# Attention's first steps moved among the last gated-unit tile, and the first stage's rows scattered into a copy of x in DRAM

## The edit

- Stage 1: x is copied in DRAM into `x_sum` (four transfers from ScalarE's queue). Each slot's result is scattered from SBUF into `x_sum` by a GpSimd indirect DMA with addition, where SyncE stored it in `slot_out`. The row indices (`target`) come from one more column block in an existing product: a slot's row goes to its token's row, and an empty place of a slot to a spare row past x.
- Stage 2: SyncE loads the 16 tiles of x from `x_sum` by plain transfers, once all scatters have landed; GpSimd's gathers with addition and the loads of x during stage 1 are gone. Each tile's mean and variance are aggregated as it leaves.
- Stage 3 is in the same block as stages 1 and 2. Its keys and probabilities lie over buffers of stage 2's intermediate. Scores of step 0 stand ahead of the down product of tile 14; scores of steps 1 and 2 stand around the turns of tile 15, ahead of its down product; the first maximum and exponentials stand among the last tile's work on VectorE and ScalarE. The loads of stage 4's first weights wait for stage 2's last product.

```diff
--- before.py
+++ after.py
...
-    slot_out = nc.dram_tensor("slot_out", [SLOTS * P, D], F32, kind="Internal").ap()
+    x_sum = nc.dram_tensor("x_sum", [T + SLOTS * P, D], F32, kind="Internal").ap()
...
-        place = ExitStack()
-        whole = [place.enter_context(nc.sbuf_tensor("ARENA", [P, ARENA_COLS], F32))]
+        whole = [st.enter_context(nc.sbuf_tensor("ARENA", [P, ARENA_COLS], F32))]
...
-                def store_y(j):
-                    sp.wait_ge(y_out, j + 1)
-                    sp.dma_start(slot_out_v[:, j, :], ysb[:, j % 2, :]).then_inc(y_stored[j % 2], 16)
...
-                    if 1 <= j <= 8:
-                        need(sp, c_turned, NT)
-                        sp.dma_start(X[:, 2 * j - 2:2 * j, :], x_v[:, 2 * j - 2:2 * j, :]).then_inc(x_in, 16)
-                    if j:
-                        store_y(j - 1)
-                store_y(SLOTS - 1)
+
+                sp.wait_ge(y_stored[0], 16 * ((SLOTS + 1) // 2))
+                sp.wait_ge(y_stored[1], 16 * (SLOTS // 2))
+                for i in range(NT):
+                    need(sp, yg_in[i % 4], 16 * (i // 4))
+                    sp.dma_start(X[:, i, :], x_sum_v[:, i, :]).then_inc(yg_in[i % 4], 16)
+
+                sp.wait_ge(iy_ready, 2 * NT - 2)
+                for i in range(4):
+                    sp.dma_start(keys4[:, i, :], ctx_v[:, i, :]).then_inc(k_in[i], 16)
+                sp.wait_ge(gu_done, 4 * NT)
+                sp.wait_ge(down_done, NT)
+                for t in range(2):
+                    load_pair(sp, t)
+                for i in range(4, NT):
+                    sp.wait_ge(s_done, CH * (i - 3))
+                    sp.dma_start(keys4[:, i % 4, :], ctx_v[:, i, :]).then_inc(k_in[i % 4], 16)
...
+                def scatter(j):
+                    if j == 0:
+                        pool.wait_ge(target_ready, 1)
+                        pool.wait_ge(x_in, 64)
+                    pool.wait_ge(y_out, j + 1)
+                    pool.indirect_dma_start(x_sum, bass.IndirectOffsetOnAxis(ap=target[:, j:j + 1], axis=0),
+                                            ysb[:, j % 2, :], None, compute_op=ALU.add).then_inc(y_stored[j % 2], 16)
+
                 for j in range(SLOTS):
                     if j in TILED:
                         normal(tile_at(j) + 1)
+                    if j:
+                        scatter(j - 1)
                     if j + 3 < SLOTS:
                         deviation(j + 3)
                     if j + HR < SLOTS:
                         gather(j + HR)
                 for n in REST[1:]:
                     normal(n)
+                scatter(SLOTS - 1)
...
-                def gather_x(i):
-
-                    need(pool, yg_in[i % 4], 16 * (i // 4))
-                    pool.indirect_dma_start(X[:, i, :], None, slot_out, bass.IndirectOffsetOnAxis(ap=slot[:, i:i + 1], axis=0),
-                                            compute_op=ALU.add).then_inc(yg_in[i % 4], 16)
-
-                pool.wait_ge(x_in, 16 * 8)
-                pool.wait_ge(y_stored[0], 16 * ((SLOTS + 1) // 2))
-                pool.wait_ge(y_stored[1], 16 * (SLOTS // 2))
-                for i in range(4):
-                    gather_x(i)
                 deviation_x(0, 1)
                 deviation_x(1, 1)
-                gather_x(4)
                 normal_h(0)
                 back_h(0, 0)
                 deviation_x(2, 2)
-                gather_x(5)
                 normal_h(1)
...
+                def query_deviations(g):
+
+                    tiles = slice(4 * g, 4 * g + 4)
+                    pool.wait_ge(x2_ready, 4 * g + 4)
+                    own.link(pool.tensor_scalar(rstd[:, tiles], mv[:, tiles, 1], EPS, None, ALU.add))
+                    own.link(pool.tensor_tensor(rstd[:, tiles], rstd[:, tiles],
+                                                neg_half[:, 0:1].to_broadcast([P, 4]), ALU.pow))
+                    pool.tensor_scalar(rstd[:, tiles], rstd[:, tiles], SCALE, None, ALU.mult).then_inc(rstd2_ready, 1)
+
                 for i in range(NT + 1):
                     step(i, i % 2)
-                    if i + 6 < NT:
-                        gather_x(i + 6)
-
+                    if i == 12:
+                        query_deviations(0)
+
+                for s in range(STEPS4):
+                    if s in (28, 44, 60):
+                        row_deviations(pool, own, s // 16 - 1)
+                    pool.wait_ge(rec_ready, s + 1)
+                    for h in range(2):
+                        last = pool.tensor_tensor(prob[s % 4][:, h, :], prob[s % 4][:, h, :],
+                                                  rec[:, s % 4, h:h + 1].to_broadcast([P, D]), ALU.mult)
+                    last.then_inc(p_ready, 1)
+                    if s == 0:
+                        pool.memset(zero2, 0.0).then_inc(zero2_set, 1)
+                    if s in (4, 7, 10):
+                        query_deviations((s - 1) // 3)
...
+                own.link(dve.tensor_tensor(pads[:, 1, :], pads[:, 0, :], bank(3)[:, 2 * SLOTS:3 * SLOTS], ALU.mult))
+                own.link(dve.tensor_tensor(pads[:, 0, :], pads[:, 0, :], pads[:, 1, :], ALU.subtract))
+                dve.tensor_tensor(target, pads[:, 0, :], token, ALU.add).then_inc(target_ready, 1)
...
-                    dve.bn_stats(stats[:, i, :], X[:, i, :]).then_inc(x2_ready, 1)
+                    own.link(dve.bn_stats(stats[:, i, :], X[:, i, :]))
+                    last = dve.bn_aggr(mv[:, i, :], stats[:, i, :])
+                    last.then_inc(x2_ready, 1)
...
+                def queries(i):
+                    dve.wait_ge(rstd2_ready, i // 4 + 1)
+                    need(dve, s_done, CH * (i - 1))
+                    dve.tensor_scalar(qn[:, i % 2, :], X[:, i, :], mv[:, i, 0:1], rstd[:, i:i + 1],
+                                      ALU.subtract, ALU.mult).then_inc(q_ready, 1)
...
                     if live(i, -2):
                         leave(i - 2)
+                    if i == NT - 1:
+                        queries(0)
                     if live(i, AHEAD):
                         enter(i + AHEAD)
                     if live(i, 0):
                         measure_i(i, 0, par)
                         product_i(i, 2, par)
+                    if i == NT - 1:
+                        largest(0)
...
-                for i in range(NT + 2):
+                for i in range(NT):
                     step(i, i % 2)
+
+                for s in range(STEPS4 + 8):
+                    i, c = s // CH, s % CH
+                    if 1 <= s <= STEPS4:
+                        inverse(s - 1)
+                    if s < STEPS4:
+                        if c == 1 and i + 1 < NT:
+                            queries(i + 1)
+                        if s:
+                            largest(s)
+                        if s == 0:
+                            cast_i(NT - 1, 1)
+                            leave(NT - 2)
+                        if s == 3:
+                            leave(NT - 1)
+                    if 3 <= s < STEPS4 + 3:
+                        pt1(s - 3)
+                    if c == 3 and i >= 2 and i - 2 < NT:
+                        leave_v(i - 2)
+                    if c == 0 and i >= 3 and i - 3 < NT:
+                        measured(i - 3)
+                    if c == 1 and i >= 3 and i - 3 < NT:
+                        spread_of(i - 3)
+                measured(NT - 1)
+                spread_of(NT - 1)
...
+                def scores(s):
+                    i, c = s // CH, s % CH
+                    if c == 0:
+                        pe.wait_ge(k_in[i % 4], 16 * (i // 4) + 16)
+                        pe.wait_ge(q_ready, i + 1)
+                    if s == 0:
+                        pe.wait_ge(gsil_ready, 4 * NT)
+                    if s == 1:
+                        pe.wait_ge(inter_ready, 4 * NT)
+                    need(pe, e_ready, s - 1)
+                    for h in range(2):
+                        rows_h = slice(h * DH, h * DH + DH)
+                        last = pe.matmul(bank(2 * (s % 2) + h), qn[rows_h, i % 2, c * P:(c + 1) * P], keys4[rows_h, i % 4, :],
+                                         start=True, stop=True)
+                    last.then_inc(s_done, 1)
+
+                def turn_p(s):
+                    pe.wait_ge(p_ready, s + 1)
+                    for h, out_before in enumerate((pt0_out, pt1_out)):
+                        need(pe, out_before, s)
+                        if s == 0:
+                            pe.wait_ge(it_out, 2 * NT - 1)
+                        for k in range(KD):
+                            last = pe.transpose(bank(4 + h)[:, k * P:(k + 1) * P], prob[s % 4][:, h, k * P:(k + 1) * P], ident[:, :])
+                        last.then_inc(p_turned, 1)
...
+                    if i == NT - 1:
+                        scores(0)
                     if live(i, -1):
                         down(i - 1)
 
                 turn_q(0, 0)
```

(200 more changed lines are left out.)

156 lines of the change are left out of this document (2 added, 154 removed).

## The computation

```python
def _L0_xattn_ref(hidden_states, token_ids, Wg, Wu, Wd):      # stage 1: one of 4 experts per token
    expert_ids = jnp.minimum(tid // tokens_per_expert, E - 1)
    for e in range(E):
        g = jax.nn.silu(jnp.einsum('bsd,fd->bsf', hidden_states, Wg[e]))
        u = jnp.einsum('bsd,fd->bsf', hidden_states, Wu[e])
        y = jnp.einsum('bsf,df->bsd', g * u, Wd[e])
        out = jnp.where((expert_ids == e)[..., None], y, out)

def _L0_ffn_ref(x, w_gate, w_up, w_down):                     # stage 2: gated unit, block-quantized
    gate = _mx_linear(x, w_gate)
    up = _mx_linear(x, w_up)
    inter = jax.nn.silu(gate) * up
    return _mx_linear(inter, w_down)

def _L1_xattn_ref(q, k, v, gamma):                            # stage 3: attention over the feature axis
    qk = jnp.einsum('bhdq,bhdl->bhql', qh, kh) * scale
    sm = jax.nn.softmax(qk, axis=-1)
    ret = jnp.einsum('bhql,bhdl->bhdq', sm, vh)
    return gamma * ret

x = x + jnp.tanh(g_xattn[0]) * _L0_xattn_ref(_layernorm(x), itok, ctx, ctx, ctx)
x = x + jnp.tanh(g_ffn[0]) * _L0_ffn_ref(_layernorm(x), w_gate, w_up, w_down)
x = x + jnp.tanh(g_xattn[1]) * _L1_xattn_ref(_layernorm(x), ctx, ctx, gamma)
x = x + jnp.tanh(g_ffn[1]) * _L1_ffn_ref(_layernorm(x), ...)  # stage 4: 64 routed experts and a shared one
```

## The kernel as it stood

| what | value |
|---|---|
| time, median of 3 runs | 1103.11 us (1102.46 to 1104.67) |
| profiled execution, its own time | 1105.25 us |
| profiled execution, span | 1103.5 us |
| TensorE matmul busy | 978.7 us, 89% of the span |
| VectorE, GpSimd, ScalarE busy | 672.1 (61%), 641.9 (58%), 401.2 us (36%) |
| granted TensorE clock, mean | 0.956 of full speed |
| stage 1 and the start | to about 204 us |
| stage 2 | about 204 to 442.9 us |
| stage 3 | from 442.9 us on |

### One profiled run, no edit

The page is one execution under the profiler, slowest core; times in us unless marked ns, Lnnn a source line. Parts: engine busy times, 40 slices in busy tenths (PEclk is TensorE's granted clock), DMA queues, the critical chain, the costliest instruction groups (busy, mean ns, idle before and its releaser), DMA issues. The chain is left out here.

```text
span 1103.5 us, 13632 instructions
## 1 busy us (share of the span) xinstructions
PE 978.7 (89%) x4378; PEld 475.3 (43%) x4400; DVE 672.1 (61%) x1238; ACT 401.2 (36%) x797; POOL 641.9 (58%) x554
## 2 busy tenths in 40 slices
PE   5999999388888897699999998998999999999960
PEld 4455554134444443344444454333555555555530
DVE  7888998677888884577777776893222222222220
ACT  4444544233444342566666643222211111111100
POOL 4666663778999885676767730336354544554530
PEclk9999999699999998899999989998999999999995
DMA  7556331401111000600005122138999999999547
GB/s 260 160 173 208 121 130 65 67 10 20 20 20 20 10 2 1 224 25 20 20 20 184 60 78 75 58 124 277 330 345 343 343 343 347 342 341 343 123 57 152
DMA packets 65171, 161.71 MB, mean 147 GB/s; under 512 B 9888, under 2 KB 10032, under 8 KB 64592
## 3 DMA queue, kind: packets, MB, share of 16 engines
q1 hardware_dynamic: 49488, 120.74, 30.9%
q0 software_dynamic: 15616, 40.12, 16.4%
HBM read 129.54 MB, written 35.48 MB: 150 GB/s over the span
## 5 line engine op out<-in xcount | busy, mean ns | idle before, releaser
L1080 POOL TENSOR_TENSOR ARENA<-ARENA 128x512 f32<-128x512 f32 x128 | 133.6, 1065 | 59.6 <-DVE ARENA L1106 59.6
L803 PE MATMUL PS<-SLAB,ARENA 128*128 128x512 bf16 x497 | 116.2, 382 | 8.0 <-DVE ARENA L642 5.3
L1361 POOL DMA_INDIRECT out<-ARENA,idx x32 | 46.0, 1437 | 131.6 <-DVE ARENA L1499 126.8
L1726 ACT ACTIVATE ARENA<-PS 96x192 f32<-96x192 f32 x64 | 20.9, 327 | 228.8 <-PE PS L1619 228.8
L1499 DVE COPY ARENA<-PS 96x512 f32<-96x512 f32 x64 | 41.1, 682 | 93.8 <-PE PS L1638 93.8
L1200 ACT ACTIVATE ARENA<-PS,ARENA 128x512 f32<-128x512 f32 x128 | 86.9, 683 | 22.9 <-DVE ARENA L1100 19.7
L1619 PE MATMUL PS<-SLAB,ARENA 128*96 128x384 f32 x240 | 83.5, 502 | 0.0
L1161 PE MATMUL PS<-ARENA 64*128 64x512 f32 x256 | 75.5, 669 | 8.3 <-DVE ARENA L1094 4.9
L1100 DVE TENSOR_REDUCE ARENA<-PS 128x2 f32<-128x1024 f32 x64 | 78.2, 1221 | 7.3 <-PE PS L1161 7.1
L372 POOL TENSOR_TENSOR XNT<-XNT,ARENA 128x1536 f32<-128x1536 f32 x16 | 45.6, 2848 | 58.6 <-DVE ARENA L545 58.6
L803 PEld LDWEIGHTS PS<-SLAB,ARENA 128*128 128x128 bf16 x512 | 48.9, 98 | 67.1 <-issue 12.5
(11 more groups left out here) (247 smaller groups left out, 1882.2 us busy)
## 6 DMA issues: line engine op xcount, KB each, us to landing
SLAB<-in_L_ffn_w_gate SPq DMA_DIRECT2D x30, 384.0 KB, 19.3
SLAB<-in_L_ffn_w_up SPq DMA_DIRECT2D x30, 384.0 KB, 20.4
X<-in_L_ffn_w_down SPq DMA_DIRECT2D x14, 768.0 KB, 17.5
SLAB<-in_L_ffn_w_down SPq DMA_DIRECT2D x10, 768.0 KB, 17.6
CT<-in_L_ffn_w_gate SPq DMA_DIRECT2D x16, 384.0 KB, 19.3
CT<-in_L_ffn_w_up SPq DMA_DIRECT2D x16, 384.0 KB, 20.5
slot_out<-ARENA SPq DMA_DIRECT2D x19, 256.0 KB, 2.0
X<-in_ctx SPq DMA_DIRECT2D x4, 1024.0 KB, 8.9
```

The lines of the kernel that those rows point to most:

```text
L803: last = pe.matmul(bank(b), QT[:, par, k * P:(k + 1) * P], w[:, k, c * D:(c + 1) * D], start=(k == 0), stop=(k == KD - 1))
L1080: last = pool.tensor_tensor(prob[:, s % 4, h, :], prob[:, s % 4, h, :], rec[:, s % 4, h:h + 1].to_broadcast([P, D]), ALU.mult)
```

## On the chip

Run time stayed within half a per cent, down by 0.25%.

The changed kernel takes 1100.96 us (median of 20 runs, 1097.55 to 1103.35) against 1103.65 us before (median of 20). The ratio is 0.9975, with a 95% interval of 0.9964 to 0.9985: faster by a quarter of a per cent, where 13 us (1.2%) were forecast.

The account below looks back on a forecast made before the run. It took VectorE to set stage 1's end and TensorE to be idle or thinly fed at the second seam, nearly full after. Terms 13 + 5 + 1 - 5 - 1 gave 13 us off: 1090 us, range 1080 to 1103.

Parts of the forecast that it names:

- The gain at the seam of stages 2 and 3: Second seam: score steps fill TensorE's gaps before the last down product, first turn of probabilities near 443; 13 us off.
- The delay that was allowed for in the last down product: Second seam: ScalarE copies the last turned tile behind the second exponentials, so the down product ends 1 us later, near 442.
- The gathers that leave GpSimd in stage 2: Stage 2: ten gathers leave GpSimd, denser TensorE saves about 5 us; gathers gone from the first tile's steps give 1 us.
- The scatters in stage 1: Stage 1: GpSimd gets 19 scatters ahead of a gather that VectorE already waits for at times; costs 5 us.
- The danger that the forecast named: Stage 1: shared GpSimd queue lands gathers 1.5 us later, losing 28 us, about 1113 us; any slower result 0.12.
- The seam of stages 1 and 2: First seam: the last scatter and a plain load of x follow the last weight scaling; costs 1 us against the gathers.

Follow-up runs that it names:

- attention alone: Against the changed kernel: no copy or scatters, results stored in slot_out and gathered with addition as before, stage 3 still in the shared block; 1091.51 us, ratio 0.9878.

## Afterwards

### Why the prediction was wrong: the copy at the start had no price

The forecast was 13 us off, 1090 us; the kernel came out faster by 0.25%, about 2.7 us. The main cause of the gap is one term that the sum left out: the 4 MB copy of x from DRAM to DRAM, issued at 13 us by ScalarE, directly ahead of the first gathers of rows. Put alone into the kernel before it made that kernel 1.04% slower, 11.6 us (1117.3 against 1105.7 us), with the first statistic of gathered rows at 31.7 us instead of 20.3 and the end of stage 1 moved by 12.6 us.

- **The gain at the seam of stages 2 and 3, 13 us.** Right. The time from the last gate product to the first turn of probabilities fell from 32.3 to 19.7 us, by 12.6. With this half of the change alone the kernel took 1091.5 us, 1.22% less than before. The delay that was allowed for in the last down product is there too: ScalarE ran the exponentials of the second step up to 446.4 us and only then the copy that the product's second half needs; from the last gate product to the end of the last down product it took 18.7 us instead of 17.5, where 1 us more was allowed for.
- **The gathers that leave GpSimd in stage 2, 5 us and 1 us for the first tile.** Right in mechanism, too small: stage 2 went from 208.4 to 199.6 us, 8.8 us, and with attention alone, where the gathers stayed, it took 208.7. The forecast took the density behind the gathers, 57.8 us of 63, for the 126 us ahead of it; with no gather at all TensorE holds 58.5 us of 63 in both stretches.
- **The scatters in stage 1, 5 us.** About right: stage 1 ended 16.1 us later, 12.6 with the copy alone, so 3.5 us are left for the scatters. No run has the scatters without the copy, so this is a remainder and not a measurement. VectorE's waits for gathered rows between 50 and 190 us grew from 4.4 to 10.8 us, but with attention alone, with neither copy nor scatter, they were already 6.7, and stage 1 ended at 203.2 us, no later than before: so these waits don't measure what the scatters cost stage 1. The danger that the forecast named, gathers that land 1.5 us later because scatters share their queue, 28 us in all, did not come: from 50 to 190 us they landed in 3.7 us (median) after 4.2 before.
- **The seam of stages 1 and 2, 1 us.** Right: 11.1 us became 11.7.
- **The copy.** The step that failed. The forecast spoke of queues, but only of GpSimd's, where scatters and gathers meet; it gave the copy on ScalarE's queue no term at all. Its cost isn't in who waits for it. Before, the 16 DMA engines that the trace counts for all queues were full up to 20 us (a share of 1.05 from 10 to 15 us, 0.97 from 15 to 20) and then fell to 0.38; with the copy they stay at 0.85 and 0.86 up to 30 us. The first gathers fall into this stretch and landed 10 us later, after 14.0 us instead of 3.8. A load of 0.5 KB that ScalarE waits for ahead of its first normalisation landed later still, so that this normalisation came 12.2 us late in the changed kernel and 12.5 with the copy alone. With the copies issued at 32.4 us instead, the changed kernel took 1090.3 us. That this is the forecast's figure is in part luck: the kernel before took 1105.7 us beside it, and stage 1 lost 6.8 us where 5 were forecast, 5.0 of them in one wait for weights beside the late copy, while stage 2 gained 8.7 where 6 were.
- **What stage 4 took back, nothing in the forecast.** Between the shared expert's first product and the first routed expert's, 84.5 us became 86.7. The second gather of rows took 7.41 us on the chain after 5.22; SyncE now issues the first of its large weight loads 0.9 us ahead of that gather's issue, where it was 0.4 us behind. With attention alone the stretch is 86.0 us, the gather 6.71, and the loads come 0.4 us ahead, so this goes with attention's half of the change and not with the copy. That the loads hold the gather back is read from the traces and was not tested.

The chain at stage 4's second gather, of before and then of after (start, length, what):

```profile
759.55 5.22 DMA ARENA<-rows,idx
```

```profile
753.68 7.41 DMA ARENA<-rows,idx
```

The terms of the sum that had a price come to 17.3 us off by their measured sizes (12.6 + 8.8 - 3.5 - 0.6); 12.6 us for the copy leave 4.7, which is the first turn of probabilities (455.9 against 451.2). The sum must close there, since the scatters' 3.5 is what is left of stage 1. Stages 3 and 4 leave 2.5 of it at the end of the span.

Part of the copy's cost is the form of its packets. One queue moved it in 128 packets of 32 KB beside gathers in packets of 2 KB. With the same bytes in 2112 packets of 2 KB at the same place the first gathers landed in 8.2 us instead of 14.0 and the kernel took 1092.6 us. The Trainium skill, page "DMA: Bandwidth & Descriptors", section "Queues, rings and completion order", states that each DMA engine goes round-robin between the queues that have work and switches only at the end of a packet. These runs agree: at equal bytes the gathers wait less when the other queue's packets are small. How many packets of the copy a gather's packet sat behind can't be read from the traces, nor whether the packets that the profile counts are the ones that the page means.

### What to carry to other kernels

A transfer that nobody waits for can be the dearest line of a change, if it is issued just ahead of a small one that everybody waits for: look at the DMA share of the stretch in which it starts, not at its own reader. Issue such bulk copies once the first latency-bound loads have landed, and if they must run beside them, describe a DRAM to DRAM copy by rows, so that it doesn't move in packets of 32 KB. Neither makes it free here: each of the two left VectorE one wait of about 5 us for weights loaded beside the copy. And where a change moves work between stages, compare the two traces event by event: here a net gain of 17 us and a loss of 13 stood behind a difference of 2.7.

### What the runs showed of the hardware that was not expected

- A contiguous DRAM to DRAM copy of 4.19 MB became 128 packets of 32 KB; by rows it became 2112 packets. Landing took 11.7 and 15.6 us (median of four parts of 1 MB).
- A gather of 128 rows of 2 KB on another queue landed in 3.8 us with no copy, 8.2 us beside the copy in small packets, and 14.0 us beside it in large ones (medians of the first four).
- A load of 0.5 KB on SyncE's queue landed after 22.9 us beside the copy in large packets, and after 10.8 us beside it in small ones.
- An indirect scatter with addition into DRAM landed in 6.2 us (median of 19) and kept GpSimd 1.64 us (median); a gather into SBUF kept it 1.24 us in the mean.
